# Two recurrent layers on one core: suffix products over both halves, more suffix buffers, an unsplit fp32 projection for two chunks, layer 1's sums by DMA, and new orders

**Trace summary.** The page is one execution under the profiler, slowest core; times in us unless marked ns, Lnnn a source line. Parts: engine busy times, 40 slices in busy tenths (PEclk is TensorE's granted clock), DMA queues, the critical chain, the costliest instruction groups (busy, mean ns, idle before and its releaser), DMA issues.

```text
span 198.7 us, 3282 instructions
## 1 busy us (share of the span) xinstructions
PE 182.4 (92%) x1218; PEld 163.1 (82%) x1218; DVE 143.5 (72%) x375; ACT 116.5 (59%) x237; POOL 7.7 (4%) x14
## 2 busy tenths in 40 slices
PE   6699999869999999996989698999999999999990
PEld 6577888657888888773989588989999999999990
DVE  0225239999999999999998999786796949421022
ACT  2335798895897697740245145446656566573650
POOL 1000020000100102330000000000000000000000
PEclk9999999988999999999999999999999999999998
DMA  5994454430050053995000000401240211204043
GB/s 112 251 229 111 106 135 76 106 105 7 0 106 0 0 109 66 185 172 107 0 3 0 0 0 5 106 0 31 78 106 3 64 44 30 81 0 109 0 106 106
DMA packets 6415, 14.16 MB, mean 71 GB/s; under 512 B 1856, under 2 KB 3328, under 8 KB 6400
## 3 DMA queue, kind: packets, MB, share of 16 engines
q1 hardware_dynamic: 4160, 9.77, 19.1%
q0 software_dynamic: 1152, 4.19, 11.2%
q10 hardware_dynamic: 1088, 0.00, 0.3%
...
## 4 chain that ended last, share of the span: by engine, by line
PE 47%; DVE 22%; ACT 7%; issue 4%; DVEq 0%
PE ps L876 27%; PE ps L853 12%; DVE suf L428 5%; PE ps L885 3%; DVE q_s L412 3%; DVE r_d L397 3%; DVE q_s L401 2%; DVE den L391 2%; ACT den L269 2%; DVE q_s L440 1%; ACT den L272 1%; PE ps L741 1%; PE ps L743 1%; PE ps L747 1%; ACT x_hi L298 1%
## 5 line engine op out<-in xcount | busy, mean ns | idle before, releaser
L876 PE MATMUL ps<-h_t,wh_f 128*128 128x128 f32 x504 | 68.5, 278 | 1.0 <-ACT h_t L291 0.8
L291 ACT ACTIVATE h_t<-ps,bias 128x64 f32<-128x64 f32 x128 | 37.2, 314 | 46.1 <-PE ps L876 38.3
L876 PEld LDWEIGHTS ps<-h_t,wh_f 128*128 128x128 f32 x504 | 61.7, 191 | 2.2 <-ACT h_t L291 1.5
L741 PE MATMUL ps<-x_hi,wt_lo 128*128 128x512 f32 x96 | 39.0, 406 | 1.7 <-ACT r_d L261 1.5
L743 PE MATMUL ps<-x_hi,wt_hi 128*128 128x512 f32 x96 | 38.2, 397 | 0.0
L747 PE MATMUL ps<-x_lo,wt_hi 128*128 128x512 f32 x96 | 30.2, 396 | 0.0
L545 DVE TENSOR_TENSOR suf<-den,h_t 128x512 f32<-128x512 f32 x15 | 10.3, 689 | 20.1 <-ACT h_t L291 20.1
L741 PEld LDWEIGHTS ps<-x_hi,wt_lo 128*128 128x128 f32 x96 | 18.3, 191 | 6.0 <-issue 2.3
L853 PE MATMUL ps<-x_hi,wx_lo 128*128 128x256 f32 (+1 forms) x72 | 21.1, 308 | 1.9 <-DVE q_s L440 1.9
L747 PEld LDWEIGHTS ps<-x_lo,wt_hi 128*128 128x128 f32 x96 | 18.4, 192 | 4.5 <-DVE x_lo L377 0.5
L743 PEld LDWEIGHTS ps<-x_hi,wt_hi 128*128 128x128 f32 x96 | 18.5, 192 | 3.6
...
## 6 DMA issues: line engine op xcount, KB each, us to landing
...
```

The lines of the kernel that those rows point to most:

```text
L291: nc.scalar.activation(h_t[:, c % 2, a, cols(t)], ps[:, 4 * (c % 2) + 2 * a + t % 2, cols(t // 2)], ACT.Tanh, bias=bias[:, 3, a:a + 1])\
L741: last = nc.tensor.matmul(to, w_lo[:, dk, rows], x_hi[:, c, dk], start=dk == 0, stop=False, skip_group_check=True)
L876: return nc.tensor.matmul(bank[:, :, cols(t // 2)], wh_f[:, dk, a * P:(a + 1) * P], twice, start=False, stop=dk == 1, skip_group_check=True)
```

**Starting point.**

- Timed runs: 200.57, 201.74, 201.87 us
- The profiled execution: 200.47 us, span 198.7 us
- Mean granted TensorE clock: 0.987
- PE, DVE, ACT, POOL busy: 182.4, 143.5, 116.5, 7.7 us
- Chain that ended last: PE 47%, DVE 22%, ACT 7%
- Instructions: 3282

**Task.**

```python
f, i = sigmoid(x @ W_f.T + b_f), sigmoid(x @ W_i.T + b_i)
f_n, i_n = f / (f + i + EPS), i / (f + i + EPS)
new = i_n * (x @ W_h.T + b_h)
logs = cumsum(log(f_n + EPS), axis=1)
scaling = exp(logs[:, -1:] - shifted(logs))       # the product of all f_n from this step to the last
x1 = x + cumsum(scaling * new, axis=1) + exp(logs) * cond[:, None, :]
...
h = scan(lambda h, z: tanh(z + h @ Wh), cond, x1 @ Wx + b)
out = x1 + h
```

**Change tried.**

- **Suffix products.** One operation per step over both halves (128 columns) instead of two of 64. There are five suffix buffers. `by_suffix` of chunks n = 3 to 6 stands later in DVE's list, and the suffix steps are written out one by one between other operations.
- **Candidates.** Chunk 4's candidate too is copied to SBUF by ACT, into a free row buffer; its product moves behind the first layer-1 chunks.
- **Projection.** Chunks 0 and 1 of x1 are no longer split: PE multiplies `den` with `wx_f` in fp32 (`project_native`), so ACT's `split_x1` and DVE's `x1_rest` fall away for them, and chunk 1's projection moves into slots 12 to 15 of chunk 0.
- **Sums of layer 1.** For chunks 0 to 6 POOL adds h into `den` with an accumulating DMA, half a chunk each, and PE transposes `den`. DVE keeps the last chunk's sums. A transposed column now holds two neighbouring steps, so the store writes rows of 1 KB.
- **Orders.** The start of all engines, DVE's list, the slots of transposes and projection pieces; the `keep_warm` fillers of chunks 1, 2 and 7 are gone.

The core of the diff:

```diff
-SUF = 3
+SUF = 5
+NATIVE = 2
...
-        PRODUCTS = [7, 6, 5, 4, 3]
-        MOVED_TO = {1: "h 1", 2: "rows 0"}
+        PRODUCTS = [7, 6, 5, 3]
+        MOVED_TO = {1: "h 1", 2: "rows 0", 4: "rows 1"}
...
-        MOVED_ORDER = [1, 2]
-        MOVED_PRODUCTS = [1, 2]
+        MOVED_ORDER = [4, 1, 2]
+        MOVED_PRODUCTS = [1, 2, 4]
...
-        SECOND_HALF = {5: (1,), 7: (0, 2), 9: (3,)}
-        OUT_STEPS = [[], [4, 5], [3, 5], [1, 3]]
+        SECOND_HALF = {6: (0,), 7: (2,), 8: (1,), 9: (3,)}
+        OUT_STEPS = [[], [4, 5], [3, 5], [2, 5]]
...
-                      [0, 4, 0, 4, 0, 0, 0, 0, 0, 0, 0, 0, 0, 0, 0, 0]]
+                      [0, 0, 0, 4, 0, 0, 0, 0, 0, 4, 0, 0, 0, 0, 0, 0]]
-        PIECES = [[0, 0, 0, 0, 0, 0, 0, 0, 0, 0, 0, 0, 0, 0, 0, 0],
+        PIECES = [[0, 0, 0, 0, 0, 0, 0, 0, 0, 0, 0, 0, 2, 2, 2, 2],
...
-                    sp.dma_start(chunk_rows(out, c)[j], o_rows[j * B:(j + 1) * B, c % 2, :])\
+                    sp.dma_start(pair_rows(c, j),
+                                 o_rows[j * B:(j + 1) * B, c % 2, :].rearrange("b (k d) -> b k d", d=D))\
...
+            def out_sum(c, th):
+
+                pool.wait_ge(h_ready, HALVES * (T * c + (th + 1) * T // 2))
+                if c >= NATIVE:
+                    pool.wait_ge(x1_lo_ready, 2 * (c - NATIVE) + 2)
+                nc.gpsimd.dma_start(den[:, c % RING, :, half_cols(th)], h_t[:, c % 2, :, half_cols(th)],
+                                    accum_op=ALU.add).then_inc(o_sum[c % 2][th], 16)
+
             for c in CAND_ORDER:
                 whole_x(c)
+            for c in range(NCH - 1):
+                for th in range(2):
+                    out_sum(c, th)
...
-                    act.wait_ge(o_ready, 2 * (c - 1))
+                    for th in range(2):
+                        act.wait_ge(o_sum[c % 2][th], 16 * (c // 2))
...
+            split_x(0)
             split_w(0)
-            split_x(0)
             split_w(1)
+            split_w(2)
             split_x(1)
             sigmoids(0)
-            split_w(2)
-            first_state()
             split_x(2)
+            inverses((0,))
             sigmoids(1)
-            inverses((0,))
             split_x(3)
             layer1_weight()
+            first_state()
...
+            move_candidate(4)
+            move_candidate(1)
             nc.scalar.preload_act_table_set("sigmoid_and_others")
-            move_candidate(1)
             move_candidate(2)
-            split_x1(0, 0)
...
-                for a in range(HALVES):
-                    if n or k:
-                        dve.wait_ge(suf_steps, HALVES * (T * n + k - 1) + a + 1)
-                    after = suf[:, n % SUF, a, cols(t + 1)] if t < T - 1 else suf[:, (n - 1) % SUF, a, cols(0)]
-                    nc.vector.scalar_tensor_tensor(suf[:, n % SUF, a, cols(t)], r_d[:, c + 1, a, cols(t)], EPS, after,
-                                                   ALU.add, ALU.mult).then_inc(suf_steps, 1)
+                if n or k:
+                    dve.wait_ge(suf_steps, T * n + k)
+                after = suf[:, n % SUF, :, cols(t + 1)] if t < T - 1 else suf[:, (n - 1) % SUF, :, cols(0)]
+                nc.vector.scalar_tensor_tensor(suf[:, n % SUF, :, cols(t)], r_d[:, c + 1, :, cols(t)], EPS, after,
+                                               ALU.add, ALU.mult).then_inc(suf_steps, 1)
...
+                    dve.wait_ge(o_in_psum, T // 2 * (c - RING + 1))
...
             by_suffix_first(0)
             product_first(0)
             chain(0, 0, 4)
             plus_decay(0, 0)
             by_suffix_first(1)
+            by_suffix(6)
             first_layer(0, 0)
             product_first(1)
-            x1_rest(0, 0)
+            moved_product(1)
             chain(0, 4, 8)
+            chain(1, 0, 4)
             plus_decay(0, 1)
-            by_suffix(6)
+            plus_decay(1, 0)
             first_layer(0, 1)
-            moved_product(1)
-            x1_rest(0, 1)
-            chain(1, 0, 4)
             chain(1, 4, 8)
-            plus_decay(1, 0)
+            product(3)
             plus_decay(1, 1)
             first_layer(1, 0)
             first_layer(1, 1)
-            x1_rest(1, 0)
-            x1_rest(1, 1)
             by_suffix(5)
-            product(3)
             moved_product(2)
             chain(2, 0, 4)
             chain(2, 4, 8)
             plus_decay(2, None)
             first_layer(2, None)
...
+                pe.wait_ge(wt_lo_ready, WT.index(H0T) + 1)
...
+            transpose_x(0)
             transpose_w(0)
-            transpose_x(0)
             transpose_w(1)
             gates(0, 0)
             transpose_x(1)
-            gates(0, 1)
             transpose_w(2)
             transpose_cond()
+            gates(0, 1)
+            transpose_x(2)
             gates(1, 0)
-            transpose_x(2)
...
+            def project_native(c, bank, steps, parts=(0, 1)):
+
+                a, par = bank // 2, bank % 2
+                for part in parts:
+                    moving = den[:, c % RING, part].rearrange("p (s r b) -> p r s b", r=2, b=B)[:, par, steps]
+                    nc.tensor.matmul(ps[:, 4 * (c % 2) + bank, steps.start * B:steps.stop * B],
+                                     wx_f[:, part, a * P:(a + 1) * P], moving,
+                                     start=steps.start == 0 and part == 0, stop=False, skip_group_check=True)
...
-                if i == 0:
-                    pe.wait_ge(o_ready, 2 * c + 2)
+                if i in (0, T // 2):
+                    pe.wait_ge(o_sum[c % 2][2 * i // T], 16 * (c // 2 + 1))
                 at = k % 2 * D + a * P
                 last = nc.tensor.transpose(ps[:, 4 * (c % 2) + k // 2, at:at + P],
-                                           suf[:, c % 2, a, k * P:(k + 1) * P], ident[:, :])
+                                           den[:, c % RING, a, cols(2 * k, 2)], ident[:, :])
...
-                idle = not transposes[slot] and not sum(pieces[:slot + 1]) and slot % 2 and slot < 2 * T - 2
-                if c > 1 and idle or c == 1 and idle and slot > 1:
-                    keep_warm(4 * ((c + 1) % 2) + 3, 2, P)
...
-            pe.wait_ge(x1_hi_ready, 1)
-            for bank in (0, 2, 1, 3):
-                project_bank(0, bank, (0, 1), first_half)
-            pe.wait_ge(x1_lo_ready, 1)
             for bank in (0, 2):
-                project_bank(0, bank, (2,), first_half)
+                project_native(0, bank, first_half)
```

More of the change, by code:

```diff
@@ L116, in build @@
         h_ready = sem("h_ready")
+        o_sum = [[sem(f"o_sum{q}_{th}") for th in range(2)] for q in range(2)]
         o_ready = sem("o_ready")
@@ L556, in _ @@
             multiplied, scaled = [], []
-            def suffixes(n):
-                for t in range(T - 1, -1, -1):
-                    suffix(n, t)
             def layer1_weight_rest():
@@ L594, in _ @@
-            ratio(2)
+            suffix(0, 7)
+            suffix(0, 6)
+            suffix(0, 5)
+            suffix(0, 4)
+            suffix(0, 3)
+            denominator(2)
+            chunk_split(4)
+            suffix(0, 2)
+            suffix(0, 1)
+            suffix(0, 0)
+            by_suffix(0)
+            product(7)
+            ratio(1)
+            ratio(2)
+            suffix(1, 7)
+            suffix(1, 6)
+            suffix(1, 5)
+            suffix(1, 4)
+            i_by_den(1)
```

208 lines of the change are left out of this document (113 added, 95 removed), and 6 rows, old and new, of tables (PIECES, TRANSPOSES).

**Effect.** Run time went down by 3.3%.

The changed kernel takes 194.51 us (median of 4 runs, 194.17 to 196.24) against 201.69 before; the ratio is 0.967 with an interval from 0.960 to 0.974. The forecast was 193.4, in a range from 189.5 to 197.8. The profiled execution took 194.83 us with a span of 193.0.

The account below looks back on a forecast made before the run. DVE was taken to bound layer 0 and PE the second half. Terms −3.4, −2.1, −0.7, −2.1 and +0.8 gave −7.5, so 193.0; part of the 1.27 up to the median made 193.4 us, range 189.5 to 197.8.

Parts of the forecast that it names:

- The front: First 30 us: x(2)'s transposes go ahead of gate matmuls, so DVE's split of n = 3 comes at 27.1, −3.0 us.
- The DVE stretch: From DVE's split of n = 3 to layer 1's first input: 63.95 us instead of 64.3; −3.4 with the front.
- (a): Suffix products on DVE: a direct dependence costs nothing, 0.204 us a step; −2.1, 191.3 us; chance 0.12.
- (b): Suffix products on DVE: a direct dependence costs 0.40 us; +1.4, 194.8 us; chance 0.12.
- Start of layer 1: PE from release to first recurrent step: fp32 reads the unsplit input, 0.95 us instead of 3.0; −2.1, step at 92.0.
- Chunk 0: Layer 1's chunk 0 on PE lasts 16.2 us instead of 16.95, −0.7; chunk 1 starts at 108.2.
- Chunks 1 and 2: Layer 1 on PE: chunk 1 takes 11.9 us, chunk 2 about 11.4, together 25.43 before; −2.1.
- The sums by DMA: Layer 1's sums by POOL's accumulating DMAs cost nothing: landing at most 5.3 us after issue, needed 5.6 behind.
- rival (f): Layer 1's DMA sums land late; beyond 5.6 us PE stops in each of chunks 2 to 7; chance 0.04.
- (c): ACT, in another order, is late and the first 30 us' gain of 3.0 is lost: 196.4 us; chance 0.10.
- (d): DVE, with pushed-back work, does not feed chunks 1 to 3 in time: about 200 us, no change; chance 0.06.
- (e): The granted clock falls in unfilled chunk 7, doubling its steps' matmul time: +4, 197.5 us; chance 0.04.

Follow-up runs that it names:

- experiment 2: Changed kernel with only the order of the first 30 us undone on ACT, PE and DVE: 197.04 us.
- experiment 3: Changed kernel with only `by_suffix` of n = 3 and 4 put back ahead of layer 1's first input: 196.03 us.
- experiment 1: Changed kernel with only the widening undone, each suffix step again two operations of 64 columns, in the new order: 194.05 us.
- experiment 9: Changed kernel without the two filler matmuls of 512 columns that wait for layer 1's first input: 194.44 us.
- experiment 10: Changed kernel with the first four transposes of chunks 3 to 6 moved from slot 3 to slot 1, three projections into slot 3: 193.69 us.
- experiment 5: Changed kernel with chunks 0 and 1 of x1 split again by ACT and DVE and projected in three products: 204.81 us.
- experiment 6: Changed kernel with chunks 0 and 1 split again, plus 12 filler matmuls on PE at slot 5 of chunk 0: 201.66 us.
- experiment 7: Changed kernel with only chunk 1's projection undone (split in two); chunk 0 stays in fp32: 197.84 us.

**Why the prediction was right, step by step.**

**What bounds the kernel.** As read: DVE up to the release, then what chunks 0 to 2 lose, then PE. Experiments 2 and 3 show that what DVE or the front saves ahead of the release reaches the end, save for what only filled a wait (2.5 us of the front for 2.5 of the time, 1.74 of 2.26 on DVE).

**The front, −3.0 foretold, −2.3 measured.** The mechanism was right, the size off, at the very start: the transposes of x(0) ahead of those of W_f were to give 0.2. PE's first transposes and first gate matmul, in the changed kernel:

```profile
5.97 1.68 PE L781 MATMUL ps<-ident,x_rows 128*128 128x128 f32 x8 [0.25 <-DMA x_rows<-in_x]
...
10.07 0.47 PE L790 MATMUL ps<-x_hi,wt_lo 128*128 128x512 f32 x1 [0.67 <-DVE wt_lo L400]
...
17.59 1.03 PE L781 MATMUL ps<-ident,x_rows 128*128 128x128 f32 x8
```

The gate matmul stood at 9.42 before, so in this execution the front began 0.65 later. It needs the weight's split too, which the new order delays. So x(2) is transposed at 17.59 and not at 16.8, and the rest of ACT's list came as summed: the split of n = 3 at 26.76 on ACT. But most of the 0.65 is this execution. In nine of the twelve profiles of kernels that start in this order the eight transposes take 1.09 and not 1.54 to 1.68; in six of the nine the gate matmul stands at 9.40 to 9.55, and DVE's split of n = 3 at 27.21 to 27.31, which makes the front 2.8 to 2.9. So the new place of x(0)'s transposes gives nothing, and costs little. Why eight transposes take longer in some executions is not shown.

**The DVE stretch, 63.95 foretold from split n = 3 to the first input, 64.1 measured**, by two errors against each other, which is luck. A direct dependence costs 0.34, not 0.32: with 42 of them and 22 free steps 18.8 against 17.3, so +1.5 instead of +0.6. The waits for ACT, 1.7 foretold, were 0.42 + 0.45. The two places were right, `chunk_split(7)` and `denominator(7)`. Of the rivals on the suffix, (a), 0.204 a step, and (b), 0.40, are both out by the ten steps in experiment 1. The Trainium skill, "VectorE: DVE Perf Modes", section "The DRAIN you can't avoid", would have chained and free steps cost alike; the rows here say 0.34 and 0.20, and the measurement decides. Deferring two `by_suffix` was worth 1.74 of the 2.26 by experiment 3.

**Start of layer 1, −2.1 foretold, −1.55 measured** (94.41 to 97.42 before; 92.00 to 93.46 after is 1.46). I left out that the last two fillers wait for the same input: 0.57 that ACT's split used to hide. By experiment 9 they cost the end next to nothing.

**Chunk 0, 16.2 foretold, 15.65 measured.** x1's second half came at 98.9 (98.1 foretold), chunk 1's input at 103.65 (102.9), 7.0 and 11.7 behind the first input, where 7.0 and 11.8 were worked out: they are late only because that was. The chunk is shorter than foretold only because it began late: the fillers put its first step off, and DVE, not PE, sets its end (experiment 9). Four fp32 records of 256 columns take 107.80 − 106.93 = 0.87, 0.22 each: the upper bound that I took.

**Chunks 1 and 2, 11.9 and 11.4 foretold, 12.27 and 11.45 measured; a chunk from there 11.08, measured 11.17.** In chunk 1 the start-to-start times show four gaps of 0.31 to 0.35 between 109.11 and 114.41, where three were counted. From chunk 3 on the first step of a chunk stands unfilled for 0.31, not 0.2 (132.83 to 134.92); experiment 10 shows that most of this was the moved transposes.

**The sums by DMA at nothing:** right, 3.8 us to landing, and PE waits for none of them, so rival (f) is out.

**The rivals (c), (d), (e):** ACT held DVE up by 0.87 in all, not by 3 (c); DVE fed chunks 1 to 3, PE waited for it only in chunk 0, for 0.65 (d); chunk 7 kept the clock (e), 1.00 from 177.5 to 188. What (e) describes does occur elsewhere: in layer 0 of the changed kernel (last section), and in layer 1 of experiments 5 to 7.

The sum came to 193.0 for an execution whose counterpart took 194.83: 0.75 from the front as it went in that execution, 0.5 from the fillers, 0.4 each from chunk 1 and the later chunks, 0.2 from the stretch, and −0.55 from chunk 0, together 1.7 of the 1.8.

**What stays open.** The value of fp32 for chunk 0 in a good order: experiments 5 and 6 hold waits that the order made. At the first step it is 1.6 us. Not undone by themselves, so not shown one by one, are the five suffix buffers, ACT's copy of chunk 4's candidate, the new slots of chunks 0 to 2 and the wider rows of the store.
